# A second mixture started beside the last chunks of a recall, and gate rows spread in two ways

**Profile.** One profiled execution on the slowest core, in us unless ns is written; L12 is line 12 of the kernel. 1 busy time (PEld: TensorE's weight loads), 2 busy tenths in 40 slices (PEclk: granted clock), 3 DMA queues, 4 the chain that ended last, 5 costly groups with the idle time before them and its releaser, 6 DMA issues. The chain is left out here.

```text
span 324.7 us, 6925 instructions; the slowest of 8 cores (321.5 to 324.7 us)
## 1 busy us (share of the span) xinstructions
PE 278.0 (86%) x2597; PEld 134.3 (41%) x2597; DVE 206.3 (64%) x589; ACT 175.2 (54%) x349; POOL 60.5 (19%) x161
## 2 busy tenths in 40 slices
PE   8998759998999989969999979767988576999994
PEld 4454222233323323414643434334776352634452
DVE  1135979999689588713567758678655678424343
ACT  2124457987799499788466656422312112466550
POOL 3211020510400101011081264231210233110100
PEclk9699996999799799999999999997999965589999
DMA  6800460000000000000000000000000000000000
GB/s 181 289 8 0 145 189 2 2 2 2 2 2 2 0 3 2 2 0 2 3 0 1 2 1 0 0 2 1 2 2 2 1 3 0 0 1 2 13 14 9
DMA packets 5718, 7.26 MB, mean 22 GB/s; under 512 B 4090, under 2 KB 4540, under 8 KB 5428
## 3 DMA queue, kind: packets, MB, share of 16 engines
q1 hardware_dynamic: 5414, 6.71, 6.9%
q10 hardware_dynamic: 270, 0.11, 0.1%
HBM read 6.54 MB, written 0.27 MB: 21 GB/s over the span
## 5 line engine op out<-in xcount | busy, mean ns | idle before, releaser
L881 ACT ACTIVATE b_prob<-bank 128x512 f32<-128x512 f32 (+1 forms) x152 | 80.9, 585 | 17.5 <-PE bank L779 16.6
L895 DVE TENSOR_REDUCE b_m<-bank 128x2 f32<-128x1024 f32 x64 | 74.5, 1219 | 7.6 <-PE bank L730 7.5
L1289 ACT ACTIVATE m_hidden<-bank 128x768 f32<-128x768 f32 (+1 forms) x48 | 35.1, 756 | 22.8 <-PE bank L1193 22.2
L794 PE MATMUL bank<-b_prob,v_all 128*9 128x256 f32 x512 | 41.5, 399 | 0.0
L779 PE MATMUL bank<-q_st,k_st 64*128 64x512 bf16 (+1 forms) x216 | 31.4, 328 | 5.3 <-ACT b_prob L881 4.4
L730 PE MATMUL bank<-k_st,q_st 64*128 64x512 bf16 x128 | 25.9, 409 | 3.1 <-DVE b_m L895 2.1
L1282 ACT COPY m_gate_rows<-bank 128x384 f32<-128x384 f32 (+1 forms) x36 | 16.3, 452 | 17.8 <-PE bank L1180 17.8
L1193 PE MATMUL bank<-m_xd,n_w 64*128 64x384 f32 (+1 forms) x96 | 23.5, 581 | 1.7 <-DVE k_answer L1928 1.7
L1207 PE MATMUL bank<-m_hidden,d_w 128*64 128x384 f32 (+1 forms) x96 | 17.7, 475 | 3.4 <-DVE m_term L1407 3.4
L671 POOL CAST b_top_part<-b_top 128x8 bf16<-128x8 f32 (+1 forms) x9 | 1.8, 201 | 97.4 <-DVE b_top L925 95.9
L1193 PE MATMUL bank<-m_xd,d_w 64*128 64x384 f32 (+1 forms) x96 | 19.5, 490 | 0.0
(11 more groups left out here) (305 smaller groups left out, 448.8 us busy)
## 6 DMA issues: line engine op xcount, KB each, us to landing
xt<-in_x SPq DMA_DIRECT2D x2, 1088.0 KB, 10.1
d_w<-in_L_ffn_rows SPq DMA_DIRECT2D x1, 520.0 KB, 12.1
d_last<-in_L_ffn_last SPq DMA_DIRECT2D x1, 520.0 KB, 14.1
n_w<-in_L_ffn_rows SPq DMA_DIRECT2D x1, 516.0 KB, 4.1
n_last<-in_L_ffn_last SPq DMA_DIRECT2D x1, 516.0 KB, 5.0
d_w<-in_L_ffn_w SPq DMA_DIRECT2D x1, 512.0 KB, 5.9
n_w<-in_L_ffn_w SPq DMA_DIRECT2D x1, 512.0 KB, 5.9
w_raw<-in_L_tok_W SPq DMA_DIRECT2D x1, 288.0 KB
```

Of the source, the lines that this page charges most:

```text
L794: last = nc.tensor.matmul(p_o[r:r + DH + 1, cols], v_all[:, y, 2 * j + e, :], prob[:, slot(e, y), cols], start=(t == 0 and half == 0), sto ...
L881: nc.scalar.activation(prob[:, U % RING, 0:w], p_s[:, U % S_RING, 0:w], ACT.Exp, scale=float(D) ** -0.5).then_inc(exp_done, 1)
L895: nc.vector.tensor_reduce(m3[:, pair, i // 2, i % 2], out, axis=AX.X, op=ALU.max).then_inc(freed_dve, 1)
L1289: nc.scalar.activation(hidden[:, n % HR, :, 0:width(k)], p_z[:, n % ZR, :, 0:width(k)], ACT.Relu).then_inc(relu_done, 1)
```

**Timings so far.**

| | before |
|---|---|
| time, median of 3 runs | 326.96 us (326.87 to 345.66) |
| the profiled execution's own time | 326.55 us |
| span of its slowest core | 324.7 us (cores: 321.5 to 324.7) |
| TensorE busy | 278.0 us, 86% |
| VectorE busy | 206.3 us, 64% |
| ScalarE busy | 175.2 us, 54% |
| GpSimd busy | 60.5 us, 19% |
| granted TensorE clock, mean of the core | 0.925 |

**Task.**

```python
h = tok_ref(x, W)
h = concatenate([h, txt], axis=1)
h = h + L0_attn(layernorm(h))
h = h + L0_ffn(layernorm(h))    # 16 experts, top 2, hidden 128, own layernorm behind
h = h + L1_attn(layernorm(h))   # the recall
h = h + L1_ffn(layernorm(h))    # 8 experts, top 2, hidden 256
```

```python
def step(carry, v_prev):
    x_state, rho = carry
    x_t = X_DECAY * x_state + relu(v_prev @ Dx.T)
    x_t = x_t / maximum(sum(abs(x_t), axis=-1, keepdims=True), L1_EPS)
    a_star = einsum('bdn,bn->bd', rho, x_t)
    y_t = relu(_ln(a_star) @ Dy.T) * relu(x_t)
    v_star = _ln(y_t @ E.T)
    rho_t = U_DECAY * rho + _ln(v_prev)[:, :, None] * x_t[:, None, :]
    return ((x_t, rho_t), v_star)

topk_scores, topk_idx = top_k(einsum('bsd,ed->bse', x, Wg) + bg, 2)
combine = sum(softmax(topk_scores)[..., None] * one_hot(topk_idx, 8), axis=-2)
for e in range(8):
    y = relu(x @ W1[e].T + b1[e]) @ W2[e].T + b2[e]
    out = out + combine[..., e:e + 1] * y
```

**Modification.**

- Gates: the split into bf16 parts is gone. TensorE transposes the fp32 gates, ScalarE copies them to gT, and a DMA writes each chunk of gT to a tensor in DRAM. The first pairs of a chunk (3, 2, 2 of 8 in the first mixture, 1, 1, 0 of 4 in the second) are still spread by a matmul, now in fp32; for the others two DMAs read each gate row from DRAM to 64 partitions. The ring of gate rows has 8 places instead of 3.
- Second mixture: it uses other banks than before, its units 0 and 1 are issued between the recall's logits and its last answer, the turns of chunks 1 and 2 move to units 7 and 10, and gate_of(0) and measure(1) are moved up into the recall's VectorE program. The recall turns and answers its chunks in another order.
- Warm matmuls: 12 and 6 around the recall's turn_la(2), and two ahead of each of the last four second layers of the first mixture.

```diff
@@ -80,10 +80,9 @@
     fold = fold.reshape(D + 1, 2 * D)
-    spread = np.zeros((PARTS * EINS, EINS // 2, P), np.float32)
-    for a in range(PARTS):
-        for e in range(EINS):
-            spread[EINS * a + e, e // 2, e % 2 * D:e % 2 * D + D] = 1
+    spread = np.zeros((EINS, EINS // 2, P), np.float32)
+    for e in range(EINS):
+        spread[e, e // 2, e % 2 * D:e % 2 * D + D] = 1
     gather = np.zeros((P, 2 * (DH + 1)), np.float32)
@@ -98,7 +97,7 @@
         "twice": np.concatenate([np.eye(D), np.eye(D)]).astype(np.float32),
-        "spread": (spread.reshape(PARTS * EINS, -1).view(np.uint32) >> 16).astype(np.uint16),
+        "spread": spread.reshape(EINS, -1),
     }
@@ -235,7 +234,7 @@
                 sp.dma_start(xt[:, h, :, :, :], x[h, :, :, :, :]).then_inc(x_in[h], 16)
-            sp.dma_start(g.spread[:, :].bitcast(U16), g.const["spread"]).then_inc(g.spread_in, 16)
+            sp.dma_start(g.spread[:, :], g.const["spread"]).then_inc(g.spread_in, 16)
             sp.wait_ge(zeroed, 1)
@@ -1023,8 +1021,8 @@
     TURN, LOGITS, GATES, OUT, LATE = range(5)
-    WARM_SCAN, LATE_SPREAD = 14, BEHIND if feed else None
-    TURN_AT, LOGITS_AT, GATES_AT = ((-1, 6, 10), (-1, 7, 12), (4, 11, 17)) if feed else ((-1, 2, 10), (-1, 4, 12), (3, 7, 15))
+    WARM_SCAN, WARM_END, LATE_SPREAD = 14, 2, BEHIND
+    TURN_AT, LOGITS_AT, GATES_AT = ((-1, 6, 10), (-1, 7, 12), (4, 11, 17)) if feed else ((-1, 7, 10), (-1, 8, 12), (4, 11, 15))
     OUT_AT, LATE_AT = [UN * (k + 1) + 6 for k in range(NCH)], [18, 19] if feed else []
@@ -1034,18 +1032,23 @@
         sem(n) for n in ("set_up", "normed", "misc_full", "misc_free", "xd_ready", "looked", "best", "gap_ready", "gap_exp", "chosen"))
-    split, kept, spread_done, spread_kept, hidden_done, relu_done, summed, weighed, joined, added = (
-        sem(n) for n in ("split", "kept", "spread", "spread_kept", "hidden", "relu", "summed", "weighed", "joined", "added"))
+    kept, spread_done, spread_kept, hidden_done, relu_done, summed, weighed, joined, added = (
+        sem(n) for n in ("kept", "spread", "spread_kept", "hidden", "relu", "summed", "weighed", "joined", "added"))
     sent, second_scaled = g.sent, sem("second_scaled")
+    gates_out, rows_in = sem("gates_out"), [sem(f"rows_in{i}") for i in range(CR)]
+    by_dma = [pr >= (SPREAD_FIRST if feed else SPREAD_SECOND)[k] for k in range(NCH) for pr in range(PR)]
+    spread_no = lambda j: by_dma[0:j].count(False)
+    dma_no = lambda j: by_dma[j % CR:j + 1:CR].count(True)
     norm, xn, plain, fnorm, vnorm = (own.get(n) for n in ("norm", "xn", "plain", "fnorm", "vnorm"))
...
     logit, top, top_at, at, gap, gap_e, den, wt1, wt2 = (own[n] for n in ("logit", "top", "top_at", "at", "gap", "gap_e", "den", "wt1", "wt2"))
-    is1, is2, gate, gate_rest, gate_part = (own[n] for n in ("is1", "is2", "gate", "gate_rest", "gate_part"))
-    p_z, p_y = bank[:, 0:4, :].rearrange("p (s q) n -> p s q n", s=2), bank[:, 4:6, :]
-    p_c, p_w, p_w_bf = bank[:, 6, :], bank[:, 7, :], bank[:, 7, :].bitcast(BF16)
+    is1, is2, gate = (own[n] for n in ("is1", "is2", "gate"))
+    z_banks, y_banks, at_c, at_w = ((0, 2), (4, 5), 6, 7) if feed else ((6, 4), (2, 1), 3, 0)
+    p_z, p_y = lambda n: bank[:, z_banks[n % ZR]:z_banks[n % ZR] + 2, :], lambda j: bank[:, y_banks[j % YR], :]
+    p_c, p_w = bank[:, at_c, :], bank[:, at_w, :]
     p_turn = lambda k: p_w if k else bank[:, 3 if feed else 5, :]
-    p_logit = lambda k: p_w if k else bank[:, 6, :]
+    p_logit = lambda k: p_w if k else bank[:, 6 if feed else 4, :]
     cols_of = lambda k: slice(first_col(k), first_col(k) + width(k))
@@ -1060,6 +1063,19 @@
     def sync(sp):
+        for j in range(NCH * PR):
+            k, pr = divmod(j, PR)
+            if pr == 0:
+                sp.wait_ge(kept, k + 1)
+                sp.dma_start(g.gates[0:E, cols_of(k)], gT[0:E, cols_of(k)]).then_inc(gates_out, 16)
+                sp.wait_ge(gates_out, 16 * (k + 1))
+            if not by_dma[j]:
+                continue
+            if j >= CR:
+                sp.wait_ge(weighed, j - CR + 1)
+            for q in range(2):
+                e = 2 * pr + q
+                sp.dma_start(gate_rows[q * D:q * D + D, j % CR, 0:width(k)], g.gates[e:e + 1, cols_of(k)].to_broadcast([D, width(k)])).then_inc(rows_in[j % CR], 16)
         if not feed:
@@ -1074,20 +1090,6 @@
         nc.gpsimd.memset(top_at[:, FULL, :], 0).then_inc(set_up, 1)
-        def split_gates(k):
-
-            ts = tiles_of(k)
-            part = lambda a: gate_part[:, ts, EINS * a:EINS * a + E]
-            pool.wait_ge(chosen, 8 * k + 8)
-            pool.wait_ge(set_up, 4)
-            nc.gpsimd.tensor_copy(part(0), gate[:, ts, :]).then_inc(split, 1)
-            pool.wait_ge(split, 4 * k + 1)
-            nc.gpsimd.tensor_tensor(gate_rest[:, ts, :], gate[:, ts, :], part(0), ALU.subtract).then_inc(split, 1)
-            pool.wait_ge(split, 4 * k + 2)
-            nc.gpsimd.tensor_copy(part(1), gate_rest[:, ts, :]).then_inc(split, 1)
-            pool.wait_ge(split, 4 * k + 3)
-            nc.gpsimd.tensor_tensor(part(2), gate_rest[:, ts, :], part(1), ALU.subtract).then_inc(split, 1)
-
         def keep_plain(k):
@@ -1158,10 +1155,12 @@
             elif what == GATES:
-                pe.wait_ge(split, 4 * k + 4)
+                if k == 0 and not feed:
+                    pe.wait_ge(recall["answers_read"], 2)
+                pe.wait_ge(chosen, 8 * k + 8)
                 for t in range(lo, hi):
                     n, rows = (t - lo) * P, rows_of(t)
-                    last = nc.tensor.transpose(p_w_bf[0:PARTS * EINS, n:n + rows], gate_part[0:rows, t, :], g.eye_bf[0:rows, 0:rows])
+                    last = nc.tensor.transpose(p_w[0:E, n:n + rows], gate[0:rows, t, :], g.eye[0:rows, 0:rows])
             else:
@@ -1172,12 +1171,13 @@
             k, pr = divmod(j, PR)
+            if by_dma[j]:
+                return
             if j:
-                pe.wait_ge(spread_kept, j)
-            if pr == 0:
-                pe.wait_ge(kept, k + 1)
-                pe.wait_ge(g.spread_in, 16)
-            nc.tensor.matmul(p_c[:, 0:width(k)], g.spread[:, pr * P:pr * P + P], gT[:, cols_of(k)], start=True, stop=True).then_inc(spread_done, 1)
+                pe.wait_ge(spread_kept, spread_no(j))
+            pe.wait_ge(kept, k + 1)
+            pe.wait_ge(g.spread_in, 16)
+            nc.tensor.matmul(p_c[:, 0:width(k)], g.spread[0:E, pr * P:pr * P + P], gT[0:E, cols_of(k)], start=True, stop=True).then_inc(spread_done, 1)
@@ -1185,12 +1185,12 @@
                 pe.wait_ge(relu_done, n - ZR + 1)
-            if n < 2 and not feed:
-                pe.wait_ge(recall["answers_read"], NCH - 1 + n)
+            if n == 1 and not feed:
+                pe.wait_ge(looked, 1)
             lo = (pr * HALVES + f) * P
...
                 r = slice(q * D, q * D + D)
-                last = nc.tensor.matmul(p_z[:, n % ZR, q, 0:width(k)], ex["w1"][r, lo:lo + P], xd[r, cols_of(k)], start=True, stop=True)
+                last = nc.tensor.matmul(p_z(n)[:, q, 0:width(k)], ex["w1"][r, lo:lo + P], xd[r, cols_of(k)], start=True, stop=True)
             last.then_inc(hidden_done, 1)
@@ -1203,15 +1203,17 @@
                 pe.wait_ge(attention["joined"], 2 + 2 * j)
+            if j == 1 and not feed:
+                pe.wait_ge(recall["answers_read"], NCH)
             for q in range(2):
-                last = nc.tensor.matmul(p_y[q * D:q * D + D, j % YR, 0:width(k)], ex["w2"][:, 2 * pr + q, f, :], hidden[:, n % HR, q, 0:width(k)],
+                last = nc.tensor.matmul(p_y(j)[q * D:q * D + D, 0:width(k)], ex["w2"][:, 2 * pr + q, f, :], hidden[:, n % HR, q, 0:width(k)],
                                         start=(f == 0), stop=(f == HALVES - 1), skip_group_check=True)
...
             for _ in range(n):
-                nc.tensor.matmul(bank[:, 5, :], g.warm[:, 0:P], g.warm[:, :], start=True, stop=True)
+                nc.tensor.matmul(bank[:, 3, :], g.warm[:, 0:P], g.warm[:, :], start=True, stop=True)
@@ -1219,14 +1221,14 @@
         else:
-            recall["tensor"](pe, lambda: misc(0, TURN), lambda: misc(0, LOGITS))
+            recall["tensor"](pe, lambda: misc(0, TURN), lambda: misc(0, LOGITS), first_layer)
         for n in range(0, UNITS_ALL + BEHIND, 2):
...
                     misc(k, what)
-                if i < UNITS_ALL:
+                if (0 if feed else 2) <= i < UNITS_ALL:
                     first_layer(i)
@@ -1240,7 +1242,13 @@
                     spread(n + 1 - BEHIND)
+                if feed and n == UNITS_ALL:
+                    pe.wait_ge(relu_done, UNITS_ALL)
+                if feed and n >= UNITS_ALL:
+                    keep_warm(WARM_END)
                 second_layer(n - BEHIND)
+                if feed and n >= UNITS_ALL:
+                    keep_warm(WARM_END)
                 second_layer(n + 1 - BEHIND)
@@ -1270,13 +1278,15 @@
             act.wait_ge(misc_full, use_of[k, GATES] + 1)
```

(100 more changed lines are left out.)

**Predicted.** VectorE's normalizations were taken to set the pace from 260 to 276 us, then TensorE, at half clock until about 286 us. Savings of 5 + 1 + 3.9 + 3 + 0.5, about 13 us, gave 314 us, range 307 to 321.

**After the run.** The edit saved 3.8% of the run time.

| | before | changed |
|---|---|---|
| undisturbed executions | 326.87 and 326.96 us | 314.54 and 314.61 us |
| ratio, 95% interval | | 0.9622 [0.9581, 0.9664] |
| median of all 4 executions | 336.28 us | 321.57 us |
| the profiled execution's own time | 326.55 us | 314.61 us |
| span of its slowest core | 324.7 us | 312.8 us |

In two of the changed kernel's four executions two cores of one die ran at a lower clock (328.53 and 335.32 us), and two of the kernel before took 345.66 and 345.60 us, which lifts both medians; the ratio leaves these four out. The changed kernel is 3.8% faster, and 0.9622 x 326.96 us makes 314.6 us, a gain of 12.4 us.

A forecast was written before the change was run, and what follows sets the result against it.

The forecast's parts named there:

- Units under VectorE's chain: Second mixture's start: about five more first-layer and two second-layer units run during VectorE's normalizations, saving 3.9 us.
- Clock in the tail: Recall's end into second mixture: warm matmuls and moved units keep TensorE's clock up, saving about 5 us plus 1 us before.
- Spreads: Both mixtures: 27 of 36 gate-row spreads leave TensorE, nine become fp32; net 3 to 7 us saved, 3 counted.
- Warm matmuls at the first mixture's end: First mixture's end: warming returns about 1.5 us of a 2.90 us low-clock drive, less 1 us cost; 0.5 us saved.
- 1 us of turns: Recall's last chunks, before 276 us: turns get faster as the clock stays up, saving about 1 us.
- VectorE's own work stays: Recall's last chunks and mixtures: VectorE's own work is unchanged, so no saving was counted for it.
- The strongest way to the other side: Near 272 us TensorE waits for VectorE, the clock falls, gate rows come late by 1 to 2 us a chunk; about 328 us.

**Why the prediction came near in its sum and was wrong in its terms.**

The main cause of the 12.4 us is the order of the second mixture: the turn of chunk 1, which waits for VectorE's normalized rows, moved from unit 2 to unit 7, so that chunk 0's units run under VectorE's last normalizations. With the turn, and the logits and gates that go with it, put back where they had been and the clock held by warm matmuls, the changed kernel took 6.4 us more (ratio 0.9818 instead of 0.9622), all of it between the second mixture's first unit and its first output (30.8 us instead of 24.2). The forecast was 13 us less, 314 us; the ratio makes 12.4 us less, 314.6 us, while the median of all four executions, 321.57 us, lies above the range of 307 to 321 us. That the sum came near the ratio was luck: errors of its terms cancelled, two terms too large and three too small.

- **Units under VectorE's chain, forecast 3.9 us: too small.** The count, five first-layer and two second-layer units moved, fits: the changed kernel ran three pairs of first layers and a pair of second layers between 266.6 and 274.8 us. The step that failed was the price: I took 0.49 us a first-layer unit from a pair of 0.97 us, which was a pair of chunk 2 with 288 columns, counted only in part. A pair of chunk 0 with 384 columns takes 1.49 us, so the same count gives 5 x 0.75 + 2 x 0.72 = 5.2 us. The turn of chunk 0's gates (0.42 us) and the first spread (0.84 us) moved with the units and were not counted; with them it is 6.5 us, and putting the turn back measured 6.4. The row that I gave for TensorE's idle time from 260 to 276 us (busy for 1.65 of 4 us) is that of 272 to 276 us alone; in the three stretches of 4 us ahead of it the engine was busy for 2.3, 4.0 and 3.1 us.
- **Clock in the tail, forecast 5 + 1 us: the mechanism right, the size twice what was measured.** Without the 18 warm matmuls (their results are read by nobody) around the recall's last turn the changed kernel took 3.2 us more; warm matmuls alone in the kernel before brought 1.5 us. I read the loss from the slowest core, where the clock was low longer than on most. With warm matmuls in the old order the clock was up for some 17 us more, but on the median core that brought only 1.1 us from the first answer to the end: TensorE reached its next wait sooner, for the turn of chunk 1 and for GpSimd's split of the gates. The Trainium skill, page "TensorE: Matmul & The Clock Gate", section "What's actually happening", says that the array's clock is either 2.4 or 1.2 GHz, by how busy the engine has lately been; the traces agree, with granted clocks of 1.00 and 0.50 and, without the 18 warm matmuls, the fall behind a stretch in which TensorE was busy 1.13 of 4 us.
- **Spreads, forecast 3 us: missed.** I took 27 times 0.32 us off TensorE, as if it did nothing else during a spread. The bf16 spreads lay beside other matmuls: the 36 had TensorE to themselves for 4.4 us, and the nine in fp32 have it for 6.7 us, 0.84 us for one of 384 columns. So TensorE lost time by this term, where the forecast had it win. In the first mixture, which keeps seven of the nine, that is 5.2 us against 3.5; it became 2.0 us longer than with the old way put back, while the end of the second became 1.3 us shorter. In the time of the whole kernel the new way is worth 0.9 us, which the intervals do not tell from nothing.
- **Warm matmuls at the first mixture's end, forecast 0.5 us: too small.** Without these eight the kernel took 3.4 us more. I counted half of one row of 2.90 us (I took it for a drive; it is the sum behind it) less 1 us for the matmuls themselves. But they filled waits: on three cores where the clock's fall cost nothing the first mixture took 62.6 us with them and without. And the clock stays low for the stretch around that row. From the first mixture's first turn to the recall's first score the median core took 60.9 + 13.2 us before, 62.6 + 10.0 us changed and 63.2 + 11.1 us without them. Of the 3.4 us a part is not theirs for certain: the slowest core then lost another 2.9 us behind the first answer, and why its clock fell there again is not shown.
- **The recall's new order, put at nothing.** VectorE had the normalized rows of chunk 1 ready 20.7 us after the first answer before, and has them 17.8 us after it now. Without the warm matmuls of the tail it is 19.2 us, so 1.4 of these 2.9 us are the clock's, for which the forecast had 1 us of turns. For the other 1.5 us it had no term ("VectorE's own work stays"). They go with the recall's new order and with VectorE's gate_of and measure moved into it, which no run took away, as none took away the move of units 0 and 1.
- **The strongest way to the other side did not come about.** TensorE did not run out of units near 272 us: on the slowest core it was busy all the time from 264 to 304 us at a clock of 1.00. And the gate rows were not late: they landed 3.3 us after their issue (2.5 to 6.4), and VectorE's waits ahead of the weighings were all ended by TensorE. The Trainium skill, page "DMA: Bandwidth & Descriptors", section "Rules for kernel authors", advises to issue a transfer early and to wait for it late, so that its fixed time is hidden; by these waits, the trace agrees for every pair that took that way.

What the single parts are worth does not add up to 12.4 us (6.4 + 3.2 + 3.4 + 0.9 make 13.9), since each was measured with the others in place and each has an interval of 1.5 to 2 us on either side.

**What to carry to other kernels.**

Where two engines take turns at being the limit, look for work of the one that is ready but stands in program order behind a wait for the other, and move the wait, not the work: one turn issued five units later was worth 6.4 us, and 6.6 on the median core, where the warm matmuls of the tail were worth 1.4. A raised clock is worth little where the engine then only waits: in the old order some 17 us more at the full clock brought the median core 1.1 us, in the new order some 10 us at the low clock cost three cores 4 us. Measure it in the order that is to be kept. When a time is read from a row, check that its shape is that of the work it stands for, and that the engine did nothing else beside it.

**What the runs showed of the hardware.**

- The same program holds its clock on some cores and loses it on others. From the first answer to the end the cores of the changed kernel took 52.4 us (five) or 53.7 to 53.8 us (three), and without the tail's warm matmuls 53.7 to 53.8 us (five) or 56.4 to 56.7 us (three); the time is that of the slowest.
- By its records a bf16 spread (48 rows, 384 columns) can run beside the fp32 matmul behind it, which begins 0.01 us after it in the rows at 286.75 us; an fp32 spread (8 or 16 rows) of as many columns holds TensorE up for 0.84 us. So 36 of the first had TensorE to themselves for 4.4 us, and nine of the second for 6.7 us.
- SyncE needs time to issue a DMA that spreads one row of DRAM over 64 partitions: 0.60 us at the median (0.44 to 1.5) for each of 54, so the 12 of one chunk of the first mixture kept its queue for about 8 us. The write of a chunk of gates took 0.27 to 0.33 us to issue.
